# Conditioning and query-bias rows spread by TensorE from one line; film weights in halves; another order on VectorE in group 0

**Profiler page.** The page is one execution under the profiler, slowest core; times in us unless marked ns, Lnnn a source line. Parts: engine busy times, 40 slices in busy tenths (PEclk is TensorE's granted clock), DMA queues, the critical chain, the costliest instruction groups (busy, mean ns, idle before and its releaser), DMA issues.

```text
span 227.5 us, 3463 instructions
## 1 busy us (share of the span) xinstructions
PE 215.7 (95%) x1260; PEld 188.1 (83%) x1260; DVE 151.6 (67%) x292; ACT 111.1 (49%) x207; POOL 72.3 (32%) x102
## 2 busy tenths in 40 slices
PE   0898999999999999999999999999999999999994
PEld 0677888897799999999999999888788878889993
DVE  0499875589799998899988973148624852445222
ACT  3157655334633355433368860494449444644440
POOL 1565763001366314752445316046004500200000
PEclk9999999999999999999999999999999999999999
DMA  5994001046866777763566462000610061002002
GB/s 166 339 411 194 3 0 46 0 156 198 274 207 215 250 231 251 232 201 119 173 221 209 133 192 79 3 0 0 225 54 0 6 218 53 3 0 92 0 3 92
DMA packets 18161, 29.86 MB, mean 131 GB/s; under 512 B 2144, under 2 KB 12128, under 8 KB 18016
## 3 DMA queue, kind: packets, MB, share of 16 engines
q1 hardware_dynamic: 15696, 21.25, 29.3%
q10 hardware_dynamic: 2448, 8.39, 9.8%
HBM read 17.58 MB, written 12.06 MB: 130 GB/s over the span
## 4 chain that ended last, share of the span: by engine, by line
PE 78%; DVE 12%; DMA 3%; ACT 2%; issue 2%; SPq 1%; ACTq 1%; DVEq 0%
PE psum L785 34%; PE psum L859 19%; PE psum L914 9%; PE psum L906 5%; PE psum L912 5%; DMA raw<-in_film_wT_dram 3%; PE psum L803 3%; ACT probs L425 2%; PE psum L797 2%; DVE row_max L652 2%; PE psum L777 1%; DVE x_rows L750 1%; SPq L195 1%; DVE raw L672 1%; DVE probsT L677 1%
## 5 line engine op out<-in xcount | busy, mean ns | idle before, releaser
L731 DVE TENSOR_TENSOR G_all<-probs,G_all 128x512 fp32r<-128x512 f32 x32 | 22.6, 717 | 44.4 <-ACT G_all L501 44.4
L859 PEld LDWEIGHTS psum<-V_all,probsT 128*128 128x128 f32 x384 | 47.4, 188 | 2.1 <-DVE probsT L677 0.8
L785 PE MATMUL psum<-hT,w 128*128 128x512 f32 x192 | 49.1, 392 | 0.0
L859 PE MATMUL psum<-V_all,probsT 128*128 128x256 f32 x384 | 48.0, 281 | 0.4 <-DVE probsT L677 0.4
L785 PE MATMUL psum<-hT,G_all 128*128 128x512 f32 x192 | 46.7, 393 | 0.0
L501 ACT ACTIVATE probs<-psum,vcol 128x512 f32<-128x512 f32 x32 | 22.0, 689 | 44.7 <-PE psum L785 44.3
L785 PEld LDWEIGHTS psum<-hT,G_all 128*128 128x128 f32 x192 | 35.0, 188 | 7.3 <-ACT probs L425 0.3
L785 PEld LDWEIGHTS psum<-hT,w 128*128 128x128 f32 x192 | 35.5, 188 | 6.8
L436 ACT CAST probsT<-keys_first 128x1024 fp32r<-128x1024 f32 x16 | 16.8, 1049 | 32.1 <-DVE raw L672 15.5
L341 POOL TENSOR_TENSOR x_rows<-x_rows,add_row 128x256 f32<-128x256 f32 x16 | 11.9, 742 | 63.8 <-DVE probsT L677 63.8
L914 PE MATMUL psum<-w,G_all 128*128 128x512 f32 x84 | 30.5, 398 | 0.0
(11 more groups left out here) (74 smaller groups left out, 256.7 us busy)
## 6 DMA issues: line engine op xcount, KB each, us to landing
keys_first<-crossing SPq DMA_DIRECT2D x64, 128.0 KB, 3.0
crossing<-raw ACTq DMA_DIRECT2D x8, 512.0 KB, 3.7
crossing<-turned ACTq DMA_DIRECT2D x7, 512.0 KB, 3.9
out_dram<-x_rows SPq DMA_DIRECT2D x7, 256.0 KB, 3.1
x_rows<-in_x_dram SPq DMA_DIRECT2D x3, 512.0 KB, 9.0
rows_crossing<-raw SPq DMA_DIRECT2D x3, 512.0 KB, 2.6
raw<-rows_crossing SPq DMA_DIRECT2D x12, 128.0 KB, 2.9
raw<-in_film_wT_dram SPq DMA_DIRECT2D x2, 512.0 KB, 8.6
```

What stands on the lines that cost most here:

```text
L731: dve.tensor_tensor(gelu[:, m, LO, :], gelu_full[:, m % 2, :], gelu[:, m, HI, :].bitcast(F32), ALU.subtract).then_inc(gelu_ready, 1)
L785: last = pe.matmul(dst, stationary(a, k), moving(b, k), start=(n == len(tiles) * len(PASSES) - 1), stop=(n == 0))
L859: last = pe.matmul(bank(6 + t % 2, D), probsT[:, t % 2, a, k, :], V_all[:, t // KT * KT + k, s, :], start=(n == 0), stop=(n == KT * len(PA ...
```

**Timings so far.**

- time, median of 3 runs: 229.34 us (229.23 to 229.49)
- profiled execution, span: 227.5 us
- TensorE matmul busy: 215.7 us, 95%
- VectorE busy: 151.6 us, 67%
- ScalarE busy: 111.1 us, 49%
- GpSimd busy: 72.3 us, 32%
- chain that ended last: PE 78%, DVE 12%, DMA 3%, ACT 2%

**Computes.**

```python
def rmsnorm(x, w):
    return x * jax.lax.rsqrt(jnp.mean(x * x, axis=-1, keepdims=True) + EPS) * w

def film(x, cond, w, b):
    ss = cond @ w + b
    scale, shift = jnp.split(ss, 2, axis=-1)
    return x * (1.0 + scale[:, None, :]) + shift[:, None, :]
B, N, D = x.shape
x_in = x
h = film(rmsnorm(x, norm1_w), cond, film1_w, film1_b)
Q = h @ q_w + q_b
K = h @ k_w + k_b
V = h @ v_w + v_b
scores = jnp.einsum('bnd,bmd->bnm', Q, K) * D ** (-0.5)
attn = jax.nn.softmax(scores, axis=-1)
out = jnp.einsum('bnm,bmd->bnd', attn, V)
x = x_in + (out @ proj_w + proj_b)
x_in = x
h = film(rmsnorm(x, norm2_w), cond, film2_w, film2_b)
h = jax.nn.gelu(h @ mlp_w1 + mlp_b1, approximate=False) @ mlp_w2 + mlp_b2
return x_in + h
```

**Change tried.** The two conditioning rows, q_b and k_b come as one line of 4 KB on one partition, over ScalarE's queue. TensorE multiplies it with a line of ones into PSUM, once for the conditioning rows and once, with the operands swapped, for q_b as columns; ScalarE copies both to SBUF. Around this TensorE transposes the identity 4 and 8 times. The three bias products move from VectorE to six small products on TensorE, and the loads of `k_w` and of the broadcast rows ahead of group 0 are gone. The film weights come in two loads, scales first. In group 0 the second column tile is made by VectorE from PSUM, and its high part by ScalarE from PSUM; G's passes begin with the high parts; the bias row of the output moves behind G's product; and on VectorE G's low parts come before three of the second batch's film products. Declarations of semaphores are left out below.

```diff
@@ -127,8 +127,9 @@
         columns_first = raw[:, GT * D:2 * GT * D].rearrange("p (a d j n) -> p a d j n", a=QT, d=DT, j=GT)
         flat_probs = probs[:, :, :].rearrange("p a n -> p (a n)")
         bv_wide = flat_probs[:, 0:DT * P].rearrange("p (t n) -> p t n", t=DT)
-        wk = flat_probs[:, 256:256 + DT * D].rearrange("p (t n) -> p t n", t=DT)
-        bias_rows = flat_probs[:, 768:768 + 2 * D].rearrange("p (r n) -> p r n", n=D)
+        bq_wide = flat_probs[:, 256:512].rearrange("p (t n) -> p t n", t=DT)
+        ones_line = flat_probs[0:1, 512:512 + P]
+        rows_line = flat_probs[0:1, 640:640 + (B + 2) * D]
         gelu_full = flat_probs[:, 0:1024].rearrange("p (a n) -> p a n", a=2)
         gelu = G_all[:, :, :, :, :].rearrange("p t a d n -> p (t a d n)").rearrange(
             "p (m a n) -> p m a n", m=HT, a=2)
...
@@ -184,6 +188,10 @@
             sem, ("hidden_done", "gelu_done", "gelu_ready", "mlp_done"))
 
 
+        def column_parts(n, d):
+
+            return max(1, n * DT + d)
+
         x_v = x.rearrange("b (p t) n -> p b t n", t=KT)
         out_v = out.rearrange("b (p t) n -> p b t n", t=KT)
 
@@ -203,12 +211,10 @@
             for e in range(DT):
                 load(qk_raw[:, e, :], qk_weights[:, e, :], wqk_in[e])
             load(vcol[:, :], vectors, vec_in)
-            load(cond_rows[0], rows[0:B, :].partition_broadcast(P), wide_in)
-            load(film_wT[0], film1_wT, film_in[0])
+            load(film_wT[0][:, 0:DT, :], film1_wT[:, 0:DT, :], film_scale_in)
+            load(film_wT[0][:, DT:, :], film1_wT[:, DT:, :], film_in[0])
             load(raw[:, QK_END:VP_END], vp_weights, wvp_in)
             load_x(1)
-            load(wk, k_w, k_in)
-            load(bias_rows[:, :, :], rows[B:B + 2, :].partition_broadcast(P), k_in)
             load(add_row[:, :, :], out_bias.partition_broadcast(P), rows_in)
             load_x(2)
             load_x(3)
@@ -243,7 +249,7 @@
                 sp.wait_ge(rows_turned, g)
                 sp.dma_start(rows_crossing[g, :, :], turned_rows).then_inc(rows_out, 16)
                 sp.wait_ge(rows_out, 16 * g)
-                sp.wait_ge(h_done, DT * (GROUPS + g))
+                sp.wait_ge(h_done, column_parts(GROUPS + g - 1, DT - 1))
                 for q in range(QT):
                     sp.dma_start(
                         columns_first[q * Q:(q + 1) * Q, :, :, :, :].rearrange("p a d j n -> p a (d j n)"),
@@ -268,6 +274,7 @@
         @block.gpsimd
         def _(pool):
             pool.memset(ident[:, :], 0.0).then_inc(zeroed, 1)
+            pool.memset(ones_line, 1.0).then_inc(line_ready, 1)
             pool.memset(power[:, :], -0.5).then_inc(ones_ready, 1)
             pool.wait_ge(zeroed, 1)
             pool.affine_select(out=ident[:, :], in_=ident[:, :], compare_op=ALU.not_equal, fill=1.0,
@@ -286,8 +293,8 @@
                 pool.tensor_tensor(rstd[:, cols], meansq[:, cols], power[:, :], ALU.pow).then_inc(rstd_done, 1)
 
             def high_columns(n, g):
-                for d in range(DT):
-                    pool.wait_ge(h_done, n * DT + d + 1)
+                for d in range(DT if n > 0 else 1):
+                    pool.wait_ge(h_done, column_parts(n, d))
                     pool.tensor_scalar(hT[:, HI, d, g * GW:(g + 1) * GW], h_full[:, d, :], 1.0, 0.0, ALU.mult, ALU.add
                                        ).then_inc(h_hi, 1)
 
@@ -395,13 +402,24 @@
                     act.wait_ge(V_done, GT * g + j + 1)
                     act.copy(V_all[:, g * GT + j, HI, :], bank(4 + j, D)).then_inc(V_hi, 1)
 
+            act.dma_start(rows_line, rows.rearrange("r n -> (r n)").rearrange("(a n) -> a n", a=1)
+                          ).then_inc(rows_line_in, 16)
+            act.wait_ge(cond_spread, 1)
+            act.copy(cond_rows[0].rearrange("p r n -> p (r n)"), bank(2)).then_inc(cond_ready, 1)
+            act.wait_ge(bq_spread, 1)
+            act.copy(bq_wide.rearrange("p t n -> p (t n)"), bank(3, D)).then_inc(bq_ready, 1)
             squares(0, GT // 2)
             for i in range(DT):
                 act.wait_ge(qk_done, i + 1)
                 act.activation(qk_w[:, HI, i, :], bank(4 + i, D), ACT.Copy, scale=SCALE).then_inc(qk_hi, 1)
                 act.activation(vp_w[:, HI, i, D:VW], bank(4 + i)[:, D:VW], ACT.Copy, scale=SCALE).then_inc(qk_hi, 1)
             act.wait_ge(coef_ready, 1)
-            columns(0, 0, slice(0, 1))
+            act.wait_ge(xT_done, 1)
+            act.activation(h_full[:, 0, :], bank(0), ACT.Identity, bias=coef[:, 0, 0:1, DT],
+                           scale=coef[:, 0, 0:1, 0]).then_inc(h_done, 1)
+            act.wait_ge(second_full, 1)
+            act.activation(hT[:, HI, 1, 0:GW], bank(1), ACT.Identity, bias=coef[:, 0, 0:1, DT + 1],
+                           scale=coef[:, 0, 0:1, 1]).then_inc(second_high, 1)
             squares(1, GT // 2)
             act.wait_ge(vp_done, 1)
             act.copy(vp_w[:, HI, :, 0:D], bank(6).rearrange("p (t n) -> p t n", t=DT)).then_inc(vp_hi, 1)
@@ -569,7 +587,11 @@
 
             def low_columns(n, tokens, parts=range(DT)):
                 for d in parts:
-                    dve.wait_ge(h_hi, n * DT + (d + 1))
+                    if n == 0 and d == 1:
+                        dve.wait_ge(second_high, 1)
+                        dve.wait_ge(second_full, 1)
+                    else:
+                        dve.wait_ge(h_hi, column_parts(n, d))
                     dve.tensor_tensor(hT[:, LO, d, tokens], h_full[:, d, :], hT[:, HI, d, tokens].bitcast(F32),
                                       ALU.subtract).then_inc(h_ready, 1)
 
@@ -578,10 +600,19 @@
 
             squares(0)
             normed_rows(0, 0, range(GT // 2))
-            dve.wait_ge(wide_in, 16)
+            dve.wait_ge(cond_ready, 1)
+            dve.wait_ge(film_scale_in, 16)
+            film_products(0, 0, g_place(LO), range(DT))
             dve.wait_ge(film_in[0], 16)
-            film_products(0, 0, g_place(LO))
+            film_products(0, 0, g_place(LO), range(DT, 2 * DT))
             coefficients(0, 0)
+            dve.wait_ge(xT_done, 1)
+            dve.wait_ge(coef_ready, 1)
+            dve.tensor_scalar(h_full[:, 1, :], bank(1), coef[:, 0, 0, 1:2], coef[:, 0, 0, DT + 1:DT + 2],
+                              ALU.mult, ALU.add).then_inc(second_full, 1)
+            dve.wait_ge(bias_summed, 1)
+            dve.tensor_scalar(small[:, 0:DT + 1], bank(3)[:, 384:384 + 2 * (DT + 1)].rearrange(
+                "p (n r) -> p n r", r=2)[:, :, 0], SCALE, None, ALU.mult).then_inc(bias_scaled, 1)
             for i in range(DT):
                 dve.wait_ge(qk_hi, 2 * i + 2)
                 for w, cols in ((qk_w[:, :, i, :], slice(0, D)), (vp_w[:, :, i, D:VW], slice(D, VW))):
@@ -590,22 +621,11 @@
                                              ).then_inc(qk_ready, 1)
             squares(1)
             low_columns(0, slice(0, GW))
-            dve.wait_ge(k_in, 32)
-            bq, bk = bias_rows[:, 0, :], bias_rows[:, 1, :]
-            for n, (a, b) in enumerate([(wk[:, j, :], bq) for j in range(DT)] + [(bk, bq)]):
-                dve.tensor_tensor_reduce(g_place(HI)(n), a, b, 1.0, 0.0,
-                                         ALU.mult, ALU.add, small[:, n:n + 1]).then_inc(bias_ready, 1)
             dve.wait_ge(vp_hi, 1)
             dve.tensor_tensor(vp_w[:, LO, :, 0:D], bank(6).rearrange("p (t n) -> p t n", t=DT),
                               vp_w[:, HI, :, 0:D].bitcast(F32), ALU.subtract).then_inc(vp_ready, 1)
             dve.wait_ge(xT_done, 1)
             normed_rows(1, GT, range(GT - 1, GT))
-            dve.wait_ge(addrow_done, 1)
-            dve.wait_ge(rows_in, 16)
-            dve.tensor_tensor(add_row[:, 0, :], bank(7, D), add_row[:, 0, :], ALU.add).then_inc(addrow_ready, 1)
-            dve.wait_ge(bias_ready, DT + 1)
-            dve.tensor_scalar(small[:, 0:DT + 1], small[:, 0:DT + 1], SCALE, None, ALU.mult).then_inc(bias_scaled, 1)
-            dve.wait_ge(bias_scaled, 1)
 
             def low_G(g):
                 for d in range(DT):
@@ -633,10 +653,15 @@
 
                 return V_all[:, TILES - GT + n % GT, LO, :]
 
-            film_products(0, 1, late_place)
+            film_products(0, 1, late_place, range(1))
+            dve.wait_ge(addrow_done, 1)
+            dve.wait_ge(rows_in, 16)
+            dve.tensor_tensor(add_row[:, 0, :], bank(7, D), add_row[:, 0, :], ALU.add).then_inc(addrow_ready, 1)
+            dve.wait_ge(bias_scaled, 1)
+            low_G(0)
+            film_products(0, 1, late_place, range(1, 2 * DT))
             coefficients(0, 1)
             squares(2)
-            low_G(0)
             for g in range(1, GROUPS):
                 low_columns(g, slice(g * GW, (g + 1) * GW))
                 low_V(g - 1)
@@ -710,7 +735,7 @@
                     b, k = divmod(t - LAG, 2 * DT)
                     if t == LAG:
                         dve.wait_ge(film_in[1], 16)
-                        dve.wait_ge(wide_in, 32)
```

(71 more changed lines are left out.)

**Outcome.** New time over old: 1.0067, so slower.

The changed kernel takes 230.68 us (median of 4, 230.35 to 231.69) where the kernel before takes 229.28 us on the same chip: ratio 1.0067, 95% interval 1.0046 to 1.0087. It is slower, by 1.4 us. The span of the profiled execution is 228.6 us against 227.5 us.

The account below looks back on a forecast made before the run. The prediction took the chain up to the second G product's start, then TensorE almost alone, as the bound. That start at 21.6 us instead of 22.63, about 1.0 us earlier, gave 228.2 us, range 226.8 to 229.4.

Parts of the forecast that it names:

- the gain is how much earlier the second G product starts: TensorE's G product of group 1: from its start, 22.59 us before, the chain is TensorE almost alone, so starting earlier shortens the run.
- the cost of overtaking the squares at nothing: VectorE's queue: G's lows come before three film products and squares, not behind them; no cost was given for this.
- the second G product 1.0 us earlier: TensorE's G product of group 1 starts at 21.6 us instead of 22.63, about 1.0 us earlier.
- group 0's transposes ending near 11.4 us and columns near 12.2: TensorE's transposes of group 0 end near 11.4 us; the columns made from them come near 12.2 us.
- the 10.7 forecast: VectorE's coefficients come near 10.7 us instead of 12.17, with film weights perhaps 0.8 us earlier and only two products behind them.
- forecast at 17.5 to 18.5: TensorE's transposes of group 1 run from 17.5 to 18.5 us, followed by its V product of 3.13 us until 21.6.
- faster weight products pay for TensorE's added work: If a busy TensorE runs the first eight weight products faster than 3.81 us, about 1.8 us pays for the added work.
- The wait of G's high part for the bias scale: The wait of G_all's high part for the bias scale, at 18.25 us before, is removed.
- G lows were forecast near 18.7 us: VectorE's low parts of group 0's G come near 18.7 us.
- Group 0's normed rows were forecast about 1 us later: ScalarE copies conditioning and bias before its squares, so group 0's normed rows come about 1 us later.
- The G product of group 0: On TensorE it starts near 13.1 us instead of 14.67 and ends near 16.6.
- a late transfer of the line: Slower case, 0.09: late line holds up normed rows and transposes by 2 us and more, giving 230.2 us.

**Why the prediction was wrong.**

It forecast 228.2 us and faster at 0.80; measured were 230.68 us against 229.28.

**The main cause.** On VectorE the change puts group 0's G lows (G's low parts, 1.40 us) ahead of group 2's squares, counting groups from 0; the film products stood ahead of these squares before as well. The squares feed GpSimd's inverse norm, which feeds the normed rows that TensorE turns. In the changed kernel the squares start at 21.24 us instead of 20.03, the normed rows at 24.67 instead of 23.28, and TensorE stands still for 1.28 us until group 2's transposes start, at 27.09 us instead of 25.80. That is 1.3 us, and the spans of the two profiled executions differ by 1.1. From there to its end the run is as long as before, 201.5 against 201.7 us. With G lows and squares swapped in the kernel before, and nothing else changed, the time rose from 229.24 to 230.60 us. With only group 2's squares and inverse norm moved ahead in the changed kernel, the ratio to before fell from 1.0067 (1.0046 to 1.0087) to 1.0027 (1.0011 to 1.0043).

**The step that failed: the gain is how much earlier the second G product starts.** In the chain of before that product, group 1's on TensorE, is where TensorE takes over, and the prediction took it as the only gate. It does start earlier, at 22.43 us instead of 22.63; with the swap alone it starts even 0.7 us earlier than before, and that run is 1.36 us slower. What stood ahead of the G lows was not waste: among it were group 2's squares, and a wait of TensorE for what hangs on them was only 0.3 us away. Before, GpSimd's rows of group 2 (four in 2.23 us from 23.28) ended at 25.51 us, and TensorE was ready for them at 25.80. The move delayed them by 1.4 us, more than that slack, and the prediction put the cost of overtaking the squares at nothing, without a reason.

**A delay that changed on the way.** Squares were 1.2 us later, GpSimd's inverse norm began only 0.8 us later (22.57 against 21.81 us), as before it had stood behind group 1's high columns, and normed rows were 1.4 us later. The two small operations of the inverse norm took 0.51 and 1.33 us instead of 0.20 and 1.01, each started while one of VectorE's column lows ran, which read two tiles of SBUF. Before, the column lows began at 22.50 us, 0.4 us after the second operation, and it took 1.01. The Trainium skill, in "SBUF — State Buffer", section "Who interferes with whom", says that a VectorE instruction with two SBUF inputs contends with a GpSimd instruction that reads SBUF. The trace agrees, with 0.3 us more on each, though no run changed this alone.

**The gain that did not come.** The prediction had the second G product 1.0 us earlier, at 21.6 us, from group 0's transposes ending near 11.4 us and columns near 12.2. Coefficients were ready at 11.38 us, 0.8 us earlier than before and 0.7 later than the 10.7 forecast, but group 0's transposes ended at 12.09 us, 1.0 us later than before. So the columns start at 12.19 us, where they started before (12.20). Group 1's squares follow the columns, so GpSimd's normed rows of group 1 start at 16.76 us, before at 16.73, and take 1.80 us instead of 1.43 with a film product beside them; group 1's transposes start at 18.61 us, forecast at 17.5 to 18.5, before at 18.30. These and the V product behind them keep TensorE busy until the second G product at 22.43, though the G lows are done at 19.59. The forecast let faster weight products pay for TensorE's added work. They took 2.48 us in the profiled run, not 3.81, but started 1.1 us later (7.44 against 6.34), and the six small bias products, 1.4 us with their weight loads and waits (9.76 to 11.16), stood behind them ahead of the transposes. With these behind the transposes the time fell from 230.47 to 229.12 us, in a kernel in which VectorE's order was put back and GpSimd took group 2's inverse norm ahead of group 1's high columns. In the two profiled executions 0.36 of these 1.35 us are faster weight products (3.29 against 3.65), so by estimate the place of the bias products is worth about 1 us there, and it is a second cause why nothing was gained. It isn't what lost 1.3 us against before, as the columns start at the same time in the two profiled executions. But 2.48 us is the least that the weight products took in five traces (up to 3.65), and the profiled execution, at 230.46, was among the faster of the four runs; in the others the columns may start later, which no trace shows.

**The terms that were right or nearly.** The wait of G's high part for the bias scale went: G lows were forecast near 18.7 us; they start at 18.19 and are done at 19.59. Group 0's normed rows were forecast about 1 us later and started 0.8 us later (8.46 against 7.65). The G product of group 0 started at 13.85 us, forecast 13.1, before 14.67. The slower case that the prediction named, a late transfer of the line, is not what happened: TensorE's spread starts at 2.85 us. That its 230.2 us lies near the measured time is luck.

**What stays open.** The ratio of 1.0027 that is left with group 2's wait removed is 0.6 us; the trace shows a 0.9 us wait for group 1's column lows there, and columns that start at 12.79 us, 0.6 us later than before, behind weight products of 3.04 us. No run took either away alone. Nor was a kernel run with group 2's squares and inverse norm ahead, the film products behind the G lows and the bias products behind the transposes, all three.

**What to carry to other kernels.**

When a statement is moved up in an in-order queue, price what moves down: follow each overtaken result through the engines that use it to the next wait of the engine that bounds the kernel, and compare the delay with the slack there. A gate read from the chain of before is a gate only in that order; the next one can stand close behind it, here 0.3 us. A gain can be checked by one number, the start of the first stretch after which the two traces are alike: here it gave 1.3 of 1.4 us, and with the swap alone 1.0 of 1.36.

**What the runs showed of the hardware.**

The same instructions up to the weight products gave these products in different times from run to run: eight of 128x258, as the trace counts them, took 2.48 us in the changed kernel's trace, 3.04, 3.29, 3.65 and 3.65 us in others with the same queue ahead of them, and 3.81 us where TensorE had done nothing before (from 6.34 us in the kernel before). They took 3.81 us, too, in the changed kernel without the eight identity transposes ahead of them, where TensorE had stood still for 1.21 us. The changed kernel's TensorE in windows (us, length, busy with count, granted clock, DMA share, GB/s):

```profile
5.70:7.50 1.80, 1.80 (x10) 1.00 0.95 279
7.50:8.50 1.00, 1.00 (x4) 1.00 0.94 356
8.50:9.50 1.00, 1.00 (x6) 1.00 1.05 354
```

Four products in one microsecond, then six in the next; the changed kernel with only VectorE's order put back has four and four. The granted clock reads 1.00, which is the upper level of 2.4 GHz, in all these windows, so the durations and not that column show the difference. The Trainium skill, in "TensorE: Matmul & The Clock Gate", section "What's actually happening", says that TensorE starts at its lower level and that activity releases the upper one. The durations agree with that in kind, though the column shows no change of level; at which product the speed rose differed from trace to trace, and the eight identity transposes bought nothing that the times show: without the eight of them the ratio was 1.0068, with them 1.0067.

Beside VectorE's film products GpSimd's three normed rows took 1.43 us with none of them, 1.80 us with one and 2.37 us with four in that time, and the film products themselves up to 0.82 instead of 0.42 us. In the first 28 us of seven traces the two small operations of its inverse norm took 0.50 to 0.70 and 1.33 to 1.34 us wherever a column low of VectorE was running when they started, and 0.20 and 1.01 to 1.03 us elsewhere.
